# Longer distances in the first batch's schedule, a ring of four for the weight pieces, and key placement from ScalarE's queue

## What was changed

The plan of the first batch gets longer distances between the steps of a front tile (normalise, transpose, high part, low part at 2, 2, 3, 4 places behind the statistics, before 0, 0, 1, 2), and most later steps move by about four places; FIRST goes from 142 to 149. The queries' and keys' units come before all values' units. The weight pieces go through four input and four output buffers (before two and three); the first four loads are issued ahead of the places, and a place saves the piece two before it and loads the one two after it. 31 pieces stand before FIRST (before 28). A unit of the first expert waits for the pieces that it needs. The 12 transfers that place the keys are issued by ScalarE, the 12 for the queries stay with SyncE. The loads of the next batch's first three tiles move ahead of the wait for the gate, its projection weights behind it.

```diff
@@ -29,7 +29,7 @@
...
-FIRST = 142
+FIRST = 149
 SLOTS = 192
...
@@ -96,10 +96,10 @@
...
-BARE = plan(front=range(8), lags=(0, 0, 1, 2), qk={6: 0, 7: 1, 10: 2, 11: 3},
-            v={8: (0, 1), 9: (2, 3), 14: (4, 5), 16: (6, 7)}, maxima=12, join=(44, 76), scores=51,
-            heads=(87, 93, 99, 105, 118, 120, 122, 124), hlags=(1, 3, 5, 7),
-            hidden=(116, 117, 119, 121, 127, 129, 131, 133), glags=(1, 2, 3), sums=136, onward=141)
+BARE = plan(front=range(8), lags=(2, 2, 3, 4), qk={8: 0, 9: 1, 12: 2, 13: 3},
+            v={15: (0, 1), 17: (2, 3), 19: (4, 5), 21: (6, 7)}, maxima=16, join=(48, 80), scores=55,
+            heads=(91, 97, 103, 109, 122, 124, 126, 128), hlags=(1, 3, 5, 7),
+            hidden=(120, 122, 124, 126, 131, 133, 135, 137), glags=(1, 3, 5), sums=143, onward=148)
 BESIDE = plan(front=(0, 3, 6, 9, 17, 20, 23, 26), lags=(1, 3, 3, 4), qk={14: 0, 15: 1, 31: 2, 32: 3},
...
@@ -109,8 +109,9 @@
...
 NSPLIT = 48
-SPLIT_SLOT = {(9 + 16 * n // 5 if n < 24 else 86 + 7 * (n - 24) if n < 28 else FIRST + 2 + 2 * (n - 28)): n
+SPLIT_SLOT = {(9 + 17 * n // 5 if n < 24 else 91 + 7 * (n - 24) if n < 31 else FIRST + 2 + 11 * (n - 31) // 5): n
               for n in range(NSPLIT)}
+RING = 4
...
@@ -139,6 +140,8 @@
...
     wso = at("wso", [P, 3, 4, 2, QC], F16, 116 * kb)
+    wst_more = at("wst_more", [P, 2, 4, QC], F32, 80 * kb)
+    wso_more = at("wso_more", [P, 4, 2, QC], F16, 88 * kb)
     x1b = at("x1b", [P, D], F32, 120 * kb)
...
@@ -226,10 +229,10 @@
...
     w_saved = sem("w_saved")
-    split_in = [sem(f"split_in{i}") for i in range(2)]
+    split_in = [sem(f"split_in{i}") for i in range(RING)]
     split_step = sem("split_step")
     split_done = sem("split_done")
-    split_saved = [sem(f"split_saved{i}") for i in range(3)]
+    split_saved = [sem(f"split_saved{i}") for i in range(RING)]
...
@@ -354,6 +357,18 @@
...
+    def split_from(n):
+        return wst[:, n % 2] if n % RING < 2 else wst_more[:, n % 2]
+
+    def split_to(n):
+        return wso[:, n % RING] if n % RING < 3 else wso_more[:]
+
+    def splits_in_place(i, n):
+
+        return (n + RING - 1 - i) // RING
+
+    qk_src = scr["qk"].rearrange("m i (hp j e) t -> m i j e hp t", hp=HP, j=2)
+
     block = ctx.enter_context(nc.Block())
...
@@ -390,12 +405,11 @@
...
             cols = slice(half * BANK, (half + 1) * BANK)
-            src = scr["qk"].rearrange("m i (hp j e) t -> m i j e hp t", hp=HP, j=2)
+            src = qk_src
             for j in range(2):
...
                     sp.dma_start(qa[r:r + E, :, cols], src[0, slot % 2, j][:, :, cols]).then_inc(qk_placed[half], 16)
-                    sp.dma_start(kz[r:r + E, :, cols], src[1, slot // 2, j][:, :, cols]).then_inc(qk_placed[half], 16)
...
@@ -435,16 +449,16 @@
...
             which, e, q, ch = split_task(n)
-            if n >= 2:
-                sp.wait_ge(split_done, n - 1)
+            if n >= RING:
+                sp.wait_ge(split_done, n - RING + 1)
             src = io["w2" if which else "w1"].rearrange("e (c p) (q n) -> e q p c n", p=P, q=4)
-            sp.dma_start(wst[:, n % 2], src[e, q][:, 4 * ch:4 * ch + 4, :]).then_inc(split_in[n % 2], 16)
+            sp.dma_start(split_from(n), src[e, q][:, 4 * ch:4 * ch + 4, :]).then_inc(split_in[n % RING], 16)
...
             dst = scr["w"].rearrange("w e q p (c a n) -> w e q p c a n", c=DC, a=2)
-            sp.dma_start(dst[which, e, q][:, 4 * ch:4 * ch + 4], wso[:, n % 3]).then_inc(split_saved[n % 3], 16)
+            sp.dma_start(dst[which, e, q][:, 4 * ch:4 * ch + 4], split_to(n)).then_inc(split_saved[n % RING], 16)
...
@@ -461,8 +475,8 @@
...
             if job == 0:
-                for i in range(3):
-                    sp.wait_ge(split_saved[i], (16 if layer else 8) * 16)
+                for i in range(RING):
+                    sp.wait_ge(split_saved[i], splits_in_place(i, NSPLIT if layer else 6 * q + 6) * 16)
             sp.dma_start(wring[:, slot].rearrange("p c a n -> p (c a n)"),
...
@@ -470,8 +484,8 @@
...
             else:
-                for i in range(3):
-                    sp.wait_ge(split_saved[i], 16 * 16)
+                for i in range(RING):
+                    sp.wait_ge(split_saved[i], splits_in_place(i, NSPLIT) * 16)
             sp.dma_start(b2b[s][:], io["b2"][bass.ds(e, 1)].to_broadcast([P, D])).then_inc(b2_in[s], 16)
...
@@ -512,13 +526,17 @@
...
         sp.dma_start(wo_raw[:], io["wo_t"]).then_inc(const_in, 16)
+        for n in range(RING):
+            load_split(n)
...
                     load_x(b, s.turn[k] + 3)
-                if b == 0 and k == 14:
+                if b and k == 2:
+                    load_wqkv(b)
+                if b == 0 and k == 17:
                     sp.wait_ge(w_split, 2)
...
@@ -537,22 +555,19 @@
...
                     load_residual(b, s.hturn[k] + 4)
-            if SPLIT_SLOT.get(K + 6, NSPLIT) < 2:
-                load_split(SPLIT_SLOT[K + 6])
             n = SPLIT_SLOT.get(K, 0)
-            if n:
-                save_split(n - 1)
-                if n + 1 < NSPLIT:
-                    load_split(n + 1)
-            if K == max(SPLIT_SLOT) + 3:
-                save_split(NSPLIT - 1)
+            if n >= 2:
+                save_split(n - 2)
+                if n + 2 < NSPLIT:
+                    load_split(n + 2)
+            if K in (max(SPLIT_SLOT) + 2, max(SPLIT_SLOT) + 4):
+                save_split(NSPLIT - 2 + (K - max(SPLIT_SLOT)) // 4)
             if b is not None and k == s.onward:
-                sp.wait_ge(gate_done, b + 1)
-                load_unit(expert_of(2 * b), 2 * b, 0, 0)
                 if b + 1 < NB:
...
                         load_x(b + 1, t)
-                    load_wqkv(b + 1)
+                sp.wait_ge(gate_done, b + 1)
+                load_unit(expert_of(2 * b), 2 * b, 0, 0)
             eb, ek = divmod(K - FIRST, SLOTS)
...
@@ -624,10 +639,10 @@
...
         def split(n):
-            src, dst = wst[:, n % 2], wso[:, n % 3]
-            pool.wait_ge(split_in[n % 2], (n // 2 + 1) * 16)
-            if n >= 3:
-                pool.wait_ge(split_saved[n % 3], n // 3 * 16)
+            src, dst = split_from(n), split_to(n)
+            pool.wait_ge(split_in[n % RING], (n // RING + 1) * 16)
+            if n >= RING:
+                pool.wait_ge(split_saved[n % RING], n // RING * 16)
             nc.gpsimd.tensor_scalar(dst[:, :, 0, :], src, WS, 1.0, ALU.mult, ALU.mult).then_inc(split_step, 1)
...
@@ -695,8 +710,10 @@
...
                 pe.wait_ge(front_lo, b * TT + 4 * half + 4)
-            if n >= 2:
+            if n >= 2 and b:
                 pe.wait_ge(v_done, b * TT + 2 + m + 1)
+            elif n >= 2:
+                pe.wait_ge(qk32_ready, n - 1)
             products = [(a, w, c) for a, w in THREE for c in range(DC)]
...
@@ -704,7 +721,9 @@
...
         def v_unit(b, u):
-            if u % 4 < 2:
+            if u < 2 and b == 0:
+                pe.wait_ge(qk32_ready, u + 3)
+            elif u % 4 < 2 and b:
                 pe.wait_ge(qk32_ready, b * 4 + 2 * (u // 4) + u % 4 + 1)
...
@@ -951,6 +970,19 @@
...
+        def place_k(b, half):
+            act.wait_ge(qk_stored[half], (b + 1) * 64)
+            if b:
+                act.wait_ge(pv_done, b * STEPS)
+            else:
+                act.wait_ge(dve_consts, 1)
+            cols = slice(half * BANK, (half + 1) * BANK)
+            for j in range(2):
+                for slot in range(3):
+                    r = j * HR + slot * E
+                    act.dma_start(kz[r:r + E, :, cols], qk_src[1, slot // 2, j][:, :, cols]
+                                  ).then_inc(qk_placed[half], 16)
+
         def maxima_high(b, qh):
...
@@ -1022,8 +1054,8 @@
...
                 act.wait_ge(split_done, NSPLIT)
-                for i in range(3):
-                    act.wait_ge(split_saved[i], 16 * 16)
+                for i in range(RING):
+                    act.wait_ge(split_saved[i], splits_in_place(i, NSPLIT) * 16)
             col = b * 2 * TT + t
...
@@ -1048,13 +1080,15 @@
...
                     front_normal(s.norm[k])
-                if b == 0 and k == 2:
+                if b == 0 and k == 3:
                     act.wait_ge(raw_in, 16)
...
                     qk_evac(b, s.qk_evac[k])
+                if k - 1 in s.qk_out:
+                    place_k(b, s.qk_out[k - 1])
                 if k - 1 in s.join:
...
@@ -1335,7 +1369,7 @@
...
                     front_stats(b, s.stats[k])
-                if b == 0 and k == 4:
+                if b == 0 and k == 5:
                     dve.wait_ge(w_high, 1)
...
@@ -1343,7 +1377,7 @@
...
                     v_unit(b, u)
-                if b == 0 and k == 11:
+                if b == 0 and k == 13:
                     dve.wait_ge(const_in, NCONST * 16)
...
                     split(gw[0][:], gw[1][:], gstage[:])
```

## The computation

```python
q, k, v = heads(layernorm(x) @ Wqk.T + b), heads(layernorm(x) @ Wv.T + b)   # 8 heads of 16
attn = softmax(q @ k.T) / sqrt(128)
x = x + layernorm((attn @ v) @ Wo.T + Wo_b)
h = layernorm(x)
ratio = mean(|h[:, 307:]|) / (mean(|h[:, :307]|) + 1e-8)          # one per batch
gates = softmax(concat(h, ratio) @ gate_w + gate_b)
top_val, top_idx = top_k(gates, 2); top_val /= sum(top_val) + 1e-8
# the two experts of a batch are those of its first token
moe = sum_i top_val[..., i] * (act_e(h @ w1[e] + b1[e]) @ w2[e] + b2[e]),  e = top_idx[:, 0, i]   # tanh, gelu, silu
out = x + layernorm(moe)
```

## The kernel as it stood

| | before |
|---|---|
| time, median of 3 runs (lowest, highest) | 2184.83 us (2179.19, 2188.0) |
| the profiled execution: time, span | 2184.87 us, 2182.9 us |
| PE busy in the span | 1966.9 us (90%) |
| POOL busy in the span | 484.9 us (22%) |
| 0 to 52 us: span, PE, DVE, ACT, POOL busy | 52.00, 13.97, 25.48, 18.18, 10.79 us |
| 52 to 94 us | 42.00, 37.55, 23.64, 5.92, 14.48 us |
| 94 to 205 us | 111.00, 55.33, 66.54, 33.67, 83.89 us |
| 205 to 310 us | 105.00, 67.46, 44.52, 65.31, 55.48 us |
| 310 to 370 us | 60.00, 43.01, 28.65, 14.44, 30.39 us |
| 370 to 480 us | 110.00, 93.51, 53.57, 20.31, 65.18 us |
| 480 to 900 us | 420.00, 393.34, 192.05, 198.46, 64.67 us |
| 900 to 1350 us | 450.00, 447.18, 214.68, 165.44, 59.50 us |

### One profiled run, no edit

The page is one execution under the profiler, slowest core; times in us unless marked ns, Lnnn a source line. Parts: engine busy times, 40 slices in busy tenths (PEclk is TensorE's granted clock), DMA queues, the critical chain, the costliest instruction groups (busy, mean ns, idle before and its releaser), DMA issues.

```text
span 2182.9 us, 26748 instructions
## 1 busy us (share of the span) xinstructions
PE 1966.9 (90%) x10928; PEld 846.4 (39%) x10928; DVE 953.4 (44%) x1417; ACT 763.2 (35%) x900; POOL 484.9 (22%) x580
## 2 busy tenths in 40 slices
PE   3737649879988899999999999999999999999998
PEld 2401234433322354553333354553333354444443
DVE  4654355547522264437642364437642363122122
ACT  3115642220367742221245542221245553220211
POOL 2387537720001243100000242100000252000013
PEclk9858869989999999999999999999999999999999
DMA  3467328560230244521122245521122244212223
GB/s 136 151 210 248 115 97 294 184 217 30 78 127 30 87 139 180 189 92 39 69 88 87 89 156 184 177 83 46 61 92 83 97 155 164 112 53 87 97 97 135
DMA packets 93142, 264.86 MB, mean 121 GB/s; under 512 B 11088, under 2 KB 47184, under 8 KB 84304
## 3 DMA queue, kind: packets, MB, share of 16 engines
q1 hardware_dynamic: 93008, 263.06, 33.9%
HBM read 181.10 MB, written 81.92 MB: 120 GB/s over the span
## 4 chain that ended last, share of the span: by engine, by line
PE 70%; POOL 7%; DMA 6%; DVE 6%; ACT 5%; issue 3%; SPq 2%; POOLq 0%; ACTq 0%; DVEq 0%
PE ps L881 26%; PE ps L870 25%; PE ps L771 4%; PE ps L702 4%; DMA wst<-in_w 4%; PE ps L730 3%; PE ps L756 3%; POOL wso L635 2%; POOL xres L618 2%; PE ps L713 1%; DMA x1b<-scr_x 1%; PE ps L687 1%; PE ps L805 1%; POOL wso L631 1%; POOL wst L633 1%
## 5 line engine op out<-in xcount | busy, mean ns | idle before, releaser
L870 PE MATMUL ps<-ht,wring 128*128 128x512 f16 x3072 | 712.2, 384 | 10.4 <-DMA wring<-scr_w 10.4
L881 PE MATMUL ps<-wring,hid 128*128 128x512 f16 x3072 | 702.3, 381 | 11.1 <-DMA wring<-scr_w 11.1
L870 PEld LDWEIGHTS ps<-ht,wring 128*128 128x128 f16 x3072 | 292.2, 99 | 406.1 <-issue 95.2
L881 PEld LDWEIGHTS ps<-wring,hid 128*128 128x128 f16 x3072 | 288.2, 98 | 379.8 <-issue 67.0
L1156 DVE TENSOR_REDUCE mpart<-ps 128x2 f32<-128x1024 f32 x256 | 309.5, 1223 | 205.4 <-PE ps L730 204.9
L966 ACT ACTIVATE p<-ps 128x1024 f32<-128x1024 f32 x256 | 260.9, 1023 | 318.6 <-PE ps L756 318.2
L1283 DVE TENSOR_TENSOR hid<-act,hid 128x512 f16<-128x512 f32 x128 | 103.1, 806 | 439.0 <-ACT hid L1012 439.0
L1011 ACT ACTIVATE act<-ps,b 128x512 f32<-128x512 f32 x128 | 87.7, 685 | 309.4 <-PE ps L870 309.2
L605 POOL TENSOR_TENSOR vare_y<-mv_y,eps 128x1 f32<-128x1 f32 x32 | 6.1, 190 | 795.6 <-DVE mv_y L1108 795.6
L1302 DVE SCALAR_TENSOR_TENSOR zt<-ps,tvs,zt 128x512 f32<-128x512 f32 x128 | 95.4, 745 | 181.2 <-PE ps L881 181.2
L771 PE MATMUL ps<-p,v 128*32 128x512 f32 x1024 | 142.9, 631 | 12.0 <-ACT p L966 12.0
(11 more groups left out here) (127 smaller groups left out, 1516.4 us busy)
## 6 DMA issues: line engine op xcount, KB each, us to landing
wring<-scr_w SPq DMA_DIRECT2D x64, 1024.0 KB, 5.7
wst<-in_w SPq DMA_DIRECT2D x48, 512.0 KB, 5.1
scr_w<-wso SPq DMA_DIRECT2D x48, 512.0 KB, 3.4
xa<-in_x SPq DMA_DIRECT2D x32, 512.0 KB, 6.5
xres<-in_x SPq DMA_DIRECT2D x32, 512.0 KB, 4.2
scr_x<-xres SPq DMA_DIRECT2D x32, 512.0 KB, 2.6
scr_z<-zt SPq DMA_DIRECT2D x32, 512.0 KB, 2.7
zt<-scr_z SPq DMA_DIRECT2D x32, 512.0 KB, 4.1
```

The source lines that it names most:

```text
L870: last = pe.matmul(dst, wring[:, slot, c, w, f % 2 * P:(f % 2 + 1) * P], ht[a][:, c, half * BANK:(half + 1) * BANK], start=third == 0 and ...
L881: last = pe.matmul(dst, hid[a][:, c, t * P:(t + 1) * P], wring[:, 2 * dh:2 * dh + 2, c, w, :], start=c == 0 and i == 0, stop=c == DC - 1 a ...
```

## On the chip

Faster: a run takes 2.5% less time than it did.

The changed kernel takes 2128.34 us (median of 4 runs, 2124.99 to 2135.28) against 2183.5 us for the kernel before (2179.19 to 2188.0, 4 runs). The ratio is 0.9751, 95% interval 0.9718 to 0.9784: about 55 us faster. The profiled execution's span fell by 54.7 us, from 2182.9 to 2128.2 us.

The account below looks back on a forecast made before the run. Before the experts, a chain of short steps tied to weight splitting by SyncE's in-order queue was the bound; later batches, the experts' matmuls. Savings 15 + 26 + 3 + 10 - 8 = 46 us gave 2138 us, range 2115 to 2166 us.

Parts of the forecast that it names:

- The front's distances: First batch's front tiles: distances of 2, 2, 3, 4 places cut TensorE's 38.0 us wait for ScalarE's normalised tiles; 15 us off.
- The maxima's stores behind the splits: Row maxima before the experts: with four buffers GpSimd splits almost back to back, both stores follow their joins; about 26 us.
- Half of the key transfers issued by ScalarE: SyncE's queue in the first batch: halving its placing issues brings the keys about 3 us sooner.
- The expert weights: TensorE's waits of 10.4 and 11.1 us for expert weights: finer thresholds, earlier splits save some 10 us, denser work a few more.
- Costs in the first batch's tail: First batch's tail: three more splits and longer distances cost about 8 us.
- Later batches are bound by the experts' matmuls and should not move.: Batches after the first: bound by the experts' matmuls, so no change in their time.
- ScalarE holding up the experts: Six later placings: evacuations held up 10 us each, only 20 us won, 2225 us; slower by over 0.5% given 0.03.

## Looking back

### Why the prediction was right in its sum, and where its terms were off

The forecast was 2138 us, range 2115 to 2166 us, that is 46 us less; 2128.34 us was measured, 55 us less. The largest single cause of the gain is the longer distance between the steps of the first batch's front tiles. Alone in the kernel before it took the time from 2179.5 to 2162.55 us (17 us), and with the short distances put back into the changed kernel the time rose from 2128.34 to 2147.43 us (19.1 us). The ring of four for the weight pieces (11.5 us, by undoing it) and the earlier loads of the next batch's tiles (9.7 us) follow; the intervals of these two overlap the changed kernel's slightly, and they rest on the traces as well: the first store of the row maxima comes 9.7 us later without the ring, and the two later steps between gates take 14.5 us more without the earlier loads. Keys placed from ScalarE are worth nothing that can be measured (2127.88 us without it).

That the sum came out is in part luck. The terms that fall before the first batch's gate, 15 + 26 + 3 - 8 = 36 us, gave 19.9 us there (about 25 us in the profiles with the earliest gates of nearly the same program), and what lies behind that gate, for which the forecast had 10 us and a few more, gave 34.8 us. Too much in one place made up for too little in the other.

- **The front's distances, forecast 15 us.** Right, and a little small: 17 to 19 us. TensorE's wait for ScalarE's normalised tiles fell from 38.0 to 11.1 us, with 8.3 us of new waits for VectorE, and it was on the path for two reasons: the keys were ready earlier (first maximum at 64.0 instead of 81.6 us), and SyncE's queue, which waits in order until it can store queries and keys, was free earlier to feed the splits. With the distances alone six pieces had reached their last splitting step by 100 us, where three had before.
- **The maxima's stores behind the splits, forecast 26 us.** This is the term that was mis-sized. The forecast took it that both stores of the row maxima would follow their joins. The delays were 21.4 and 4.7 us; in the changed kernel they are 9.4 and 3.1 us, so 13.5 us were won, and with the two input and three output buffers put back the time rises by 11.5 us (2139.84 us). The step that failed is the reading that with two buffers load and split alternate, 4.4 us each, and that four buffers would make GpSimd split back to back. In the kernel before GpSimd already did so: eight pieces from 103.13 to 139.5 us, 4.55 us each, with some 0.5 us idle for every two pieces. In the changed kernel a piece still takes 4.34 us (1.02 + 1.04 + 2.12 us and gaps), a load behind the keys' placing and other transfers took 13.59 us to land, and the eleventh piece, which the first store stands behind, ends at 112.9 us, later than the join at 104.4 us. What the ring gave is that splitting ran further ahead (the eleventh piece at 112.9 instead of 118.1 us with the old buffers) and that the store waits for one piece fewer. The Trainium skill, "GPSIMD Engine Reference", Engine selection, puts an elementwise operation with two inputs at about twice VectorE's time on GpSimd and one with a single input near line rate. No step of this kernel runs on both engines, but the trace agrees between the two kinds: 2.12 us against 1.04 us for the same 128 x 1024 elements.
- **Half of the key transfers issued by ScalarE, forecast 3 us.** Wrong: 0 us. With them back on SyncE the second half's placing was issued by 75.4 instead of 70.2 us, the first maximum came 1.0 us and the first store of the maxima 1.9 us later, and the time was the same. The Trainium skill, "DMA: Bandwidth & Descriptors", Issuing engines are not separate DMA queues, says that transfers issued from several engines run on the same 16 DMA engines and that only the time to issue them is saved. The runs agree: six transfers instead of twelve took SyncE 2.7 instead of 7.1 us to issue there, and this did not reach the end.
- **The expert weights, forecast 10 us and a few more.** Too small, and won elsewhere in part. The wait of the first unit did not move (10.4 to 10.5 us): it runs from the gate to the landing, and waiting only for the pieces that it needs does not shorten that. The wait before layer 2 went (11.1 us to none), and the whole of the first expert's layer 1 went from 157.0 to 138.6 us. With the old buffers put back it took 143.2 us, with 28 instead of 31 pieces split ahead of the experts 145.8 us, so the ring and the pieces' places seem to share that gain; the rest of it was not isolated. Nearly all of it is waiting: TensorE was busy for 132.7 of the 157.0 us and is now for 129.9 of the 138.6 us.
- **Costs in the first batch's tail, forecast 8 us.** About right. From the second half's first store of the maxima to the first gate it took 120.5 us before and 126.4 us in the changed kernel. With 28 pieces instead of 31 ahead of the experts the first gate came at 285.8 us; 31 pieces gave 297.0 us, and 291.9 us in the kernel with the tile loads put back, which differs only from there on. These 6 to 11 us come back before the second gate, 7.2 us of them in layer 1, and that gate is at 806.4 us with 28 and 807.7 us with 31.
- **"Later batches are bound by the experts' matmuls and should not move."** Wrong: the two later steps between gates fell by 14.0 us. With the loads of the next batch's three tiles and its projection weights put back behind the gate they took 14.5 us more again. The forecast took TensorE for the bound throughout and passed over the change of batch, where SyncE issued all of a batch's first loads at once; the residual tile behind them landed 12.87 us after its issue (12.31 us in the kernel before), GpSimd waited for it, and the front's chain ended in a TensorE wait of 3.53 us.
- **ScalarE holding up the experts while it waits for stored keys**, the way to a slower kernel. It did not happen: the steps are the same with and without it within 2 us.

Undone one at a time, distances, ring and load order give 19.1 + 11.5 + 9.7 = 40 us of the 55 us, if they add (39 us when each is taken from its ratio to the kernel before). The pieces' places may hold another 5 to 8 us, which is not settled. The rest is not isolated: the queries' and keys' units ahead of the values', the later places and the way the parts act on one another were not tried apart.

### What to carry to other kernels

In a queue that is taken in order, ask for each wait what stands behind it: here the keys' store held the weight loads, and a front that ended earlier gave twice. A deeper ring buys only the difference to the next limit, so read the timeline of the engine behind the buffers before crediting the whole wait: a chain of waits that shows load, split, load, split does not show what that engine does meanwhile. Where a kernel is 90% busy, look at its seams; loads that do not need an answer belong ahead of the wait for it.

### What the runs showed of the hardware that had not been expected

A 512 KB tile that usually lands in about 4 us (median 4.1 us in the same trace) took 12.87 us when it was issued behind some 4 MB of other loads in the same 3 us (a 1 MB unit, three tiles of 512 KB and 1.5 MB of projection weights), and the load of a weight piece, 512 KB as well, took 13.59 us behind the keys' placing, another piece's load and 3 MB of stores. The 16 DMA engines were busy for 85% of the stretch from 60 to 95 us in which it fell. TensorE's granted clock was 0.50 from 95 to 150 us in the kernel before, where it was busy 18.36 of 55 us, that is the lower of its two levels, 1.2 GHz; in the changed kernel, busy 31.55 of 55 us, it was 0.60.
